# Zeroing the future in the exponentials on GpSimd in place of masking products on TensorE, with a new order

## The chip, the cores and the metric

The kernel runs on one core of one Trainium2 chip. The metric is the device time of one execution in microseconds (us). Before the change three runs gave 3096.76, 3098.86 and 3108.57 us; the median is 3098.86. The core has TensorE (matrix products; its weight loads are shown apart), VectorE, ScalarE, GpSimd, and SyncE, which issues DMAs. Each engine works through its own queue of instructions in the order written, and waits on semaphores for the others.

## The reference

Eight batches of 512 tokens with 256 features go through two decoder layers. The first layer has two quantised attentions (softmax rounded to 8 bits) and a gated feed-forward part. The second has an exact causal self-attention, an exact attention to the context, and a mixture of eight experts of which each token uses two. Cut to what matters here, with H = 16 heads of HD = 16 features:

```python
def _attn(q_in, k_in, v_in, wq, bq, wk, bk, wv, bv, wo, bo, causal):
    Q = (q_in @ wq + bq).reshape(Bq, Sq, H, HD)
    Kp = (k_in @ wk + bk).reshape(Bq, Sk, H, HD)
    V = (v_in @ wv + bv).reshape(Bq, Sk, H, HD)
    scores = jnp.einsum('bqhd,bkhd->bhqk', Q, Kp) / jnp.sqrt(jnp.float32(HD))
    if causal:
        mask = jnp.tril(jnp.ones((Sq, Sk), bool))
        scores = jnp.where(mask, scores, -jnp.inf)
    a = jax.nn.softmax(scores, axis=-1)
    o = jnp.einsum('bhqk,bkhd->bqhd', a, V).reshape(Bq, Sq, Dm)
    return o @ wo + bo
...
x = _layernorm(x + _attn(x, x, x, sa_wq, sa_bq, sa_wk, sa_bk, sa_wv, sa_bv, sa_wo, sa_bo, True), ln1_g, ln1_b)
x = _layernorm(x + _attn(x, encoder_output, encoder_output, ca_wq, ca_bq, ca_wk, ca_bk, ca_wv, ca_bv, ca_wo, ca_bo, False), ln2_g, ln2_b)
x = _layernorm(x + _moe(x, router_w, router_b, e_w1, e_b1, e_w2, e_b2), ln3_g, ln3_b)
```

## The kernel before

The transformer layers take the first 2500 us or so, the experts the rest. The work of the layers is cut into steps, each with a kind, a batch `B`, a stage `s` and a number `n`. Stages 0 and 1 are the quantised attentions, 2 the feed-forward part, 3 the causal and 4 the context attention, 5 and 6 norm and routing. `program_steps` says which step waits for which; `program_order` is a list scheduler that takes, among the steps that are able, the one with the lowest due time. The due times are a table of numbers (`DUE`, in units of 50 ns) that was found by a search; `TIMES` and `HOPS` hold assumed lengths. Every engine then walks the same order and emits the steps of its own kind, so the table sets the order on all engines. Batches overlap: while batch `B` is in its causal stage, the first quantised attention of the next one begins on the same engines.

The steps of an exact attention work on four groups of four heads, and each head on four tiles of 128 keys:

- `A` (TensorE, line 3341) makes scores with queries on the partitions, `am` (VectorE, line 3043) takes the largest of each row. In the causal stage each `A` tile has a masking product `hide_future` on its diagonal (line 3344). This one stays.
- `ms` (GpSimd), `MT` (TensorE) and `mt` (ScalarE) split the maxima in three parts and turn them into extra rows of the queries.
- `B` (TensorE, line 3363) makes the transposed scores, keys on the partitions, with the maximum already taken off by these rows. In the causal stage the diagonal 128x128 of each tile then gets the product `hide_future_t` (line 3366), which adds -1e30 where the key is later than the query. That is the triangle product. A `B` step holds two tiles, in the last group one in most batches.
- `E2` (ScalarE, lines 3194 and 3196) takes the exponential from PSUM into the buffer `ex` (named `big` in the profile).
- `AV2` (TensorE, line 3380) multiplies `ex` with the values, which have a column of ones for the row sums. For each pair of key tiles the first `AV2` waits for the last `E2` of that pair.
- `n1` (VectorE, line 3048), `n2` (GpSimd, line 2812) and `n3` turn and divide the sums.

The quantised attention beside it has the kinds `S` (TensorE, line 3310), `M` and `nb` (VectorE), `E` (ScalarE, line 3175), `R` and `RS` (VectorE), `Q` (GpSimd, line 2782, the quantising step), `T` (TensorE, line 3318, turns the probabilities), `ev` (VectorE, line 3035) and `AV` (TensorE, line 3330). GpSimd also does norms (`rs`, `xn`), gains and biases (`gb`, `bi`) and the splitting of queries and keys (`spk`, `spq`).

Where the scheduler sees TensorE without work for 400 ns or more and a bank is free, it puts in a filler product, kind `W` (line 3208), whose result nobody reads.

Of the kernel before, what the change touches and what calls it, by code (L numbers as in the profile page):

```python
# [15 lines left out]
P = 128  # L16
# [62 lines left out]
def place_taken(B):  # L79
# [24 lines left out]
    "rp": "places_ready", "own": "early_blocks_listed"}  # L104
# [194 lines left out]
    },  # L299
    ("LC", 1): {  # L300
        0: "840",
        1: "4263",
        2: "8985",
        3: "14569",
        4: "20189",
        5: "25802",
        6: "31390",
        7: "37024",
    },
# [3723 lines left out]
```

## Time and profile before

| | |
|---|---|
| runs, us | 3098.86 (median), 3096.76, 3108.57 |
| the profiled execution | 3101.93 us, its span 3100.2 us |
| TensorE busy | 92% of the span, mean granted clock 0.973 |
| VectorE, ScalarE, GpSimd busy | 69%, 63%, 48% |
| triangle products (line 3366) | 512 |
| fillers (line 3208) | 806 |
| quantising steps (line 2782) | 1024, 694 ns each |

The profile is of one execution. Spans on TensorE are modelled from start to end of a pipelined product, so that those of neighbours overlap; what a product takes from its neighbours is the distance between two starts. A row of waits names the engine's line that waited, what it waited for, the us in total, how many times, and the longest.

### The profile page before, as it was taken

The page shows a single profiled execution, that of the slowest core. Times are in us where ns is not written, and L with a number is a line of the kernel's source. Part 1 is how long each engine was busy: PE and PEld are TensorE (multiplying, and loading weights), DVE is VectorE, ACT ScalarE, POOL GpSimd, SP SyncE. Part 2 cuts the span into 40 slices and gives each one's busy share as a digit, 9 for nine tenths or more (in the row PEclk, how much of TensorE's full clock was granted, in tenths as well). Part 3 has the DMA queues.
Part 4 walks back from the last instruction along what each step waited for, and adds up shares of the span by engine and source line. Part 5 has one row for each costly group of instructions (what it writes and reads, how often), then busy time and mean ns, then how long its engine had stood idle before and what let it go on. Part 6 is the DMA issues. An engine that isn't in the chain of part 4 may idle for free. (4 is left out here: it accounts for less than half of the span.)

```text
span 3100.2 us, 58007 instructions
## 1 busy us (share of the span) xinstructions
PE 2863.0 (92%) x19140; PEld 1702.2 (55%) x19140; DVE 2145.4 (69%) x5111; ACT 1952.4 (63%) x4168; POOL 1486.9 (48%) x2258
## 2 busy tenths in 40 slices
PE   7999999999999999999899999998799899999991
PEld 3445453644454455445453554454445368999991
DVE  4897797879798788878897878798656722111115
ACT  4676667676767686868768676777455354444442
POOL 4665472666267445826672666375624522111115
PEclk9999999999999999999999999998999899999995
DMA  4001331333042204212231322132343259999995
GB/s 116 28 17 58 84 96 32 86 68 87 25 106 62 79 28 109 72 55 68 77 93 35 103 52 72 32 102 64 116 118 89 88 195 332 324 325 329 323 322 164
DMA packets 264462, 358.82 MB, mean 116 GB/s; under 512 B 30558, under 2 KB 235486, under 8 KB 257808
## 3 DMA queue, kind: packets, MB, share of 16 engines
q1 hardware_dynamic: 254960, 336.97, 36.4%
q0 software_dynamic: 6480, 17.58, 1.6%
q8 instruction: 139, 2.28, 0.3%
q10 hardware_dynamic: 2768, 1.06, 0.1%
q14 instruction: 115, 0.94, 0.1%
HBM read 292.55 MB, written 64.86 MB: 115 GB/s over the span
## 5 line engine op out<-in xcount | busy, mean ns | idle before, releaser
L3175 ACT ACTIVATE quant<-ps,nbias,sc 128x512 f32<-128x512 f32 x1024 | 790.0, 781 | 217.2 <-DVE nbias L3023 148.6
L2782 POOL TENSOR_SCALAR quant<-quant,rstep 128x512 f16<-128x512 f32 x1024 | 710.4, 694 | 434.0 <-DVE rstep L3029 263.7
L3043 DVE TENSOR_REDUCE m<-ps 128x1 f32<-128x512 f32 (+3 forms) x1024 | 557.2, 582 | 219.2 <-PE ps L3341 128.9
L3020 DVE TENSOR_REDUCE nmax_beside_scale<-ps 128x2 f32<-128x1024 f32 x512 | 622.2, 1215 | 66.9 <-PE ps L3310 64.6
L3035 DVE TENSOR_SCALAR big<-ps 128x1024 bf16<-128x1024 f16 x512 | 349.1, 682 | 47.1 <-PE ps L3318 44.0
L3739 ACT ACTIVATE hT<-moe_ps,expert_b 128x128 f32<-128x128 f32 x568 | 207.4, 367 | 271.3 <-PE moe_ps L3653 232.8
L3341 PE MATMUL ps<-kst,qst 96*128 96x512 bf16 (+3 forms) x1024 | 320.2, 349 | 49.8 <-DVE m L3043 19.9
L3318 PEld LDWEIGHTS ps<-id,quant 128*128 128x128 f16 x4096 | 255.3, 98 | 183.7 <-issue 109.5
L3318 PE MATMUL ps<-id,quant 128*128 128x128 f16 x4096 | 317.7, 221 | 27.0 <-DVE big L3035 16.4
L3194 ACT ACTIVATE big<-ps 128x256 f32<-128x256 f32 (+1 forms) x608 | 252.4, 472 | 93.3 <-PE ps L3366 60.2
L3934 DVE COPY words<-plain_rows 128x3 uint32 x71 | 12.0, 169 | 419.3 <-PE moe_ps L3705 419.3
L3363 PE MATMUL ps<-qst,kst 108*128 108x512 bf16 (+3 forms) x1024 | 283.5, 343 | 11.1 <-ACT big L3194 5.0
L3595 POOL DMA_INDIRECT rows_out<-yb,words x71 | 69.7, 982 | 438.0 <-DVE yb L3941 438.0
L3288 PE MATMUL ps<-xT,wring 128*128 128x512 f32 x512 | 257.2, 607 | 0.9 <-ACT xT L3090 0.3
L3341 PEld LDWEIGHTS ps<-kst,qst 96*128 96x128 bf16 x1024 | 96.8, 98 | 257.5 <-DVE m L3043 168.3
L3208 PE MATMUL ps<-idb 128*128 128x512 bf16 x806 | 224.9, 391 | 10.4 <-DVE parity L2822 7.3
L3380 PE MATMUL ps<-big,v_f 128*32 128x512 f32 (+3 forms) x2048 | 218.1, 524 | 3.5 <-ACT big L3194 3.2
L3196 ACT ACTIVATE big<-ps 128x1024 f32<-128x1024 f32 x208 | 201.5, 1024 | 25.3 <-PE ps L3363 20.0
L3310 PE MATMUL ps<-quant 32*128 32x512 bf16 x1024 | 191.1, 389 | 27.3 <-ACT quant L3175 22.2
L3175 ACT ACTIVATION_READ_ACCUMULATOR quant<-ps,nbias,sc 128x1 f32 x1024 | 209.9, 205 | 0.0
L3265 PE MATMUL ps<-xT,wring 128*128 128x512 f32 x384 | 200.1, 621 | 5.3 <-ACT kf L3136 2.5
L3183 ACT ACTIVATE qst<-ps 12x1024 bf16<-12x1024 bf16 x128 | 123.7, 1008 | 103.1 <-PE ps L3350 102.2
(295 smaller groups left out, 4797.4 us busy)
## 6 DMA issues: line engine op xcount, KB each, us to landing
e_w<-in_L_xattn_e_w_dram SPq DMA_DIRECT2D x70, 1024.0 KB, 7.5
quant<-in_L_xattn_e_w_dram SPq DMA_DIRECT2D x36, 1024.0 KB, 7.3
uT<-in_L_xattn_e_w_dram SPq DMA_DIRECT2D x36, 1024.0 KB
wring<-in_L_xattn_ff_w_dram SPq DMA_DIRECT2D x96, 256.0 KB, 2.9
parts<-parts_sb SPq DMA_DIRECT2D x64, 384.0 KB, 2.6
qst<-parts SPq DMA_DIRECT2D x32, 768.0 KB, 6.0
kst<-parts SPq DMA_DIRECT2D x32, 384.0 KB, 4.8
plain_rows<-rows_in SPq DMA_DIRECT2D x71, 140.0 KB, 2.6
```

The costliest lines, as they stand in the source:

```text
L2782: nc.gpsimd.tensor_scalar(pq[:, u % 2, h, :], probs[:, u % 2, h, :], rstep[:, u % 2, h:h + 1], HALF_ROUND, ALU.mult, ALU.add).then_inc(SIG ...
L3020: nc.vector.tensor_reduce(nmax[:, s, RING_AT[n % 2]:RING_AT[n % 2] + 2], ps[:, a:a + 2, :], AX.X, ALU.max, negate=True).then_inc(SIG["M"], 1)
L3035: nc.vector.tensor_scalar(probs_t[:, g % 2, 2 * p:2 * p + 2, :, t * P:(t + 1) * P], PT, -HALF_ROUND, WMAX, ALU.add, ALU.min).then_inc(SIG[ ...
L3043: nc.vector.tensor_reduce(m32[:, g % 2, t, h:h + 1], bank(("A", B, s, n))[:, 0:width], AX.X, ALU.max, negate=True).then_inc(SIG["am"], 1)
L3175: nc.scalar.activation(probs[:, u % 2, h, :], ps[:, BANKS[("S", B, s, u)][h], :], ACT.Exp, bias=nbias[:, u % 2, h:h + 1], scale=sc[:, s:s ...
L3194: last = nc.scalar.activation(ex[:, half, h, j, i0:N], ps[:, from_, i0:N], ACT.Exp, scale=SCALE)
L3208: nc.tensor.matmul(ps[:, BANKS[e][0], :], idb[:, :], idb[:, :].unsqueeze(1).broadcast_to([P, NT, P]), start=True, stop=True)
L3288: last = nc.tensor.matmul(bank(e), wt[:, k, (f % 2) * P:(f % 2 + 1) * P], xT[:, k, :], start=(k == 0), stop=(k == KT - 1))
L3318: last = nc.tensor.transpose(PT[:, h, j, :], pq[:, n % 2, h, j * P:(j + 1) * P], id16[:, :])
L3341: last = nc.tensor.matmul(bank(e)[:, 0:width], qst[0:PAIR_ROWS, head, t * P:(t + 1) * P], kst[0:PAIR_ROWS, head, 0:width], start=True, sto ...
L3363: last = nc.tensor.matmul(dst[:, i0:N], kst[0:rows_, head, jt * P:(jt + 1) * P], qst[0:rows_, head, i0:N], start=True, stop=not causal(s))
L3380: last = nc.tensor.matmul(OUTX[SLOT * h:SLOT * (h + 1), i0:N], v_f32[:, jt, SLOT * head:SLOT * (head + 1)], ex[:, half, h, j, i0:N], start ...
```

## The change

The second masking product is gone from `B`, and the constant `hide_future_t` with it. A new kind of step, `cs`, on GpSimd, follows each `E2` of the causal stage: for each tile that this `E2` wrote it runs one `affine_select` in place on the diagonal 128x128 of `ex`, which writes 0.0 where the key is later than the query. `AV2` of the causal stage waits for `cs` where it waited for `E2`. The assumed lengths of `B` and `cs` are set, and the whole table of due times is new.

```diff
@@ TIMES
+    ("cs", 1): (290, 300), ("cs", 2): (570, 585),
...
-    ("AV2", 4, 1): (902, 1065), ("AV2", 4, 2): (902, 1065), ("AV2", 4, 3): (995, 1065), ("B", 3, 0, (0, 1)): (500, 661),
+    ("AV2", 4, 1): (902, 1065), ("AV2", 4, 2): (902, 1065), ("AV2", 4, 3): (995, 1065), ("B", 3, 0, (0, 1)): (392, 553),
...
@@ DUE
     ("M", 0): {
...
-        3: "15502 67 43 42 85 42 38 37 150 38 56 121 26 58 32 70 49 51 65 40 41 56 47 53 39 45 39 39 53 45 28 69",
+        3: "15474 26 106 28 88 46 64 35 69 59 83 126 26 79 28 54 37 54 70 41 43 65 40 42 47 40 55 39 44 46 40 56",
...
@@ def program_steps
+                if s == 3:
+                    step("cs", B, s, n, ("E2", B, s, n))
             for j in range(NT):
                 n = NT * g + j
-                step("AV2", B, s, n, ("E2", B, s, last_b(B, s, g, j // 2)), ("dV", B, s, 1), n and ("AV2", B, s, n - 1),
+                step("AV2", B, s, n, ("cs" if s == 3 else "E2", B, s, last_b(B, s, g, j // 2)), ("dV", B, s, 1), n and ("AV2", B, s, n - 1),
...
@@ def transformer, the constants on GpSimd
-            nc.gpsimd.memset(hide_future_t[:, :], 0.0).then_inc(s_set, 1)
...
-            nc.gpsimd.affine_select(out=hide_future_t[:, :], in_=hide_future_t[:, :], compare_op=ALU.is_ge, fill=MASKED,
-                                    base=0, pattern=[[1, P]], channel_multiplier=-1).then_inc(s_set, 1)
...
@@ the steps on GpSimd
+                if kind == "cs":
+                    g, p, h, js = b_place(B, s, n)
+                    half = ex_half(B, s, g, p)
+                    after(pool, "E2", B, s, n)
+                    for j in js:
+                        i0 = lo(s, 2 * p + j)
+                        tile = ex[:, half, h, j, i0:i0 + P]
+                        last = nc.gpsimd.affine_select(out=tile, in_=tile, compare_op=ALU.is_ge, fill=0.0,
+                                                       base=0, pattern=[[1, P]], channel_multiplier=-1)
+                    last.then_inc(SIG["cs"], 1)
...
@@ the steps on TensorE
-                                                qst[0:rows_, head, i0:N], start=True, stop=not causal(s))
-                        if causal(s):
-                            last = nc.tensor.matmul(dst[:, i0:i0 + P], idb[:, :], hide_future_t[:, :], start=False, stop=True)
+                                                qst[0:rows_, head, i0:N], start=True, stop=True)
...
-                        after(pe, "E2", B, s, last_b(B, s, g, p))
+                        after(pe, "cs" if causal(s) else "E2", B, s, last_b(B, s, g, p))
```

Three places show what moves. The first is TensorE in the middle of batch 3's causal stage, where the maxima of the fourth group are turned (`idb,mparts`) and the second half of the stage begins. `big,v_f` are exact sums, `qst,kst` transposed scores, `quant` scores of the quantised attention, `idb` alone a filler. Before:

```order
2469 L3363 MATMUL ps<-qst,kst 128x128
2470 L3366 MATMUL ps<-hide_future_t,idb 128x128
2471 L3208 MATMUL ps<-idb 128x512
2472 L3350 MATMUL ps<-idb,mparts 12x128 x4
2473 L3310 MATMUL ps<-quant 128x512 x4
2474 L3380 MATMUL ps<-big,v_f 32x384 x4
2475 L3380 MATMUL ps<-big,v_f 32x256 x4
2476 L3380 MATMUL ps<-big,v_f 32x128 x4
2477 L3249 MATMUL ps<-id,xn 128x128 x4
2478 L3363 MATMUL ps<-qst,kst 128x512
2479 L3366 MATMUL ps<-hide_future_t,idb 128x128
2480 L3310 MATMUL ps<-quant 128x512 x4
```

and now:

```order
2284 L3229 MATMUL ps<-idb 128x512
2285 L3331 MATMUL ps<-quant 128x512 x4
2286 L3229 MATMUL ps<-idb 128x512 x2
2287 L3371 MATMUL ps<-idb,mparts 12x128 x4
2288 L3399 MATMUL ps<-big,v_f 32x512 x4
2289 L3399 MATMUL ps<-big,v_f 32x384 x4
2290 L3399 MATMUL ps<-big,v_f 32x256 x4
2291 L3399 MATMUL ps<-big,v_f 32x128 x4
2292 L3384 MATMUL ps<-qst,kst 128x512
2293 L3229 MATMUL ps<-idb 128x512
2294 L3331 MATMUL ps<-quant 128x512 x2
```

The products of line 3366 are gone from behind those of line 3363 (now 3384); the first exact sums of the third group (128x512) stand later, behind the turning; there are three fillers before that and one behind it, where there was one.

The second place is the end of the same stage on TensorE now, up to the last exact sums:

```order
2338 L3229 MATMUL ps<-idb 128x512
2339 L3384 MATMUL ps<-qst,kst 128x256
2340 L3331 MATMUL ps<-quant 128x512 x2
2341 L3229 MATMUL ps<-idb 128x512 x3
2342 L3331 MATMUL ps<-quant 128x512 x2
2343 L3384 MATMUL ps<-qst,kst 128x128
2344 L3229 MATMUL ps<-idb 128x512 x3
2345 L3399 MATMUL ps<-big,v_f 32x256 x4
2346 L3399 MATMUL ps<-big,v_f 32x128 x4
```

Between the last transposed scores and the last exact sums stand three fillers; before the change one pair of quantised scores stood there, with the fillers ahead of the scores.

The third place is GpSimd where the quantising steps (`quant<-quant,rstep`) of the next batch begin inside that stage. Before:

```order
503 L2812 TENSOR_TENSOR opack<-otr,sums 128x16x16
504 L2782 TENSOR_SCALAR quant<-quant,rstep 128x512 x6
505 L2747 TENSOR_SCALAR xn<-X,minus_mean,rstd 128x256 x3
506 L2782 TENSOR_SCALAR quant<-quant,rstep 128x512 x4
507 L2747 TENSOR_SCALAR xn<-X,minus_mean,rstd 128x256
508 L2782 TENSOR_SCALAR quant<-quant,rstep 128x512 x4
509 L2790 TENSOR_TENSOR kf<-kf,parts_sb 128x512
510 L2793 CAST parts_sb<-kf 128x512
```

and now:

```order
556 L2833 TENSOR_TENSOR opack<-otr,sums 128x16x16
557 L2795 AFFINE_SELECT big<-big 128x128
558 L2803 TENSOR_SCALAR quant<-quant,rstep 128x512 x4
559 L2758 TENSOR_SCALAR xn<-X,minus_mean,rstd 128x256 x3
560 L2795 AFFINE_SELECT big<-big 128x128 x2
561 L2803 TENSOR_SCALAR quant<-quant,rstep 128x512 x4
562 L2758 TENSOR_SCALAR xn<-X,minus_mean,rstd 128x256
563 L2795 AFFINE_SELECT big<-big 128x128
564 L2803 TENSOR_SCALAR quant<-quant,rstep 128x512 x2
565 L2795 AFFINE_SELECT big<-big 128x128
566 L2803 TENSOR_SCALAR quant<-quant,rstep 128x512 x4
567 L2811 TENSOR_TENSOR kf<-kf,parts_sb 128x512
```

The selections (line 2795) stand singly and in twos between the quantising steps. Over the whole program there are 512 of them on `ex`, and the fillers of TensorE are 841 in place of 806.

## Rows read from the trace of the kernel before

**Rows 1.** The page's busy us by engine (share of the span), and instructions.
```profile
PE 2863.0 (92%) x19140; PEld 1702.2 (55%) x19140; DVE 2145.4 (69%) x5111; ACT 1952.4 (63%) x4168; POOL 1486.9 (48%) x2258
```
**Rows 2.** Groups by shape: busy us, mean ns | idle us before, releaser.
```profile
L3208 PE MATMUL ps<-idb 128*128 128x512 bf16 x806 | 224.9, 391 | 10.4 <-DVE parity L2822 7.3 <-ACT xT L3090 1.6 <-DVE otr L3048 0.9
...
L3366 PE MATMUL ps<-hide_future_t,idb 128*128 128x128 bf16 x512 | 102.0, 222 | 0.0
...
L3366 PEld LDWEIGHTS ps<-hide_future_t,idb 128*128 128x128 bf16 x512 | 50.7, 99 | 5.0 <-issue 4.0
```
**Rows 3.** Busy time by stretch, eight causal stages; last columns clock, DMA share, GB/s.
```profile
core 0: us, PE busy (x) PEld busy (x) DVE busy (x) ACT busy (x) POOL busy (x), PEclk, DMA share, GB/s
...
914.00:977.00 63.00, 58.98 (x493) 30.52 (x492) 51.45 (x119) 54.57 (x132) 42.42 (x73) 1.00 0.25 65
1204.00:1269.00 65.00, 60.22 (x478) 31.16 (x476) 49.88 (x116) 53.36 (x129) 42.44 (x72) 0.92 0.18 49
...
sum 509.00, PE 468.51 PEld 247.75 DVE 401.24 ACT 411.64 POOL 316.87; mean PE 58.56 PEld 30.97 DVE 50.15 ACT 51.46 POOL 39.61
```
**Rows 4.** The same eight stretches, fillers (line 3208) alone.
```profile
sum 509.00, PE 33.45 PEld 9.93; mean PE 4.18 PEld 1.24
```
**Rows 5.** Busy time in the nine stretches outside, up to 2485 us.
```profile
sum 1976.00, PE 1853.13 PEld 957.95 DVE 1593.42 ACT 1277.54 POOL 1040.88; mean PE 205.90 PEld 106.44 DVE 177.05 ACT 141.95 POOL 115.65
```
**Rows 6.** Timeline of TensorE: start us, length us; triangle products and what follows.
```profile
1206.88 0.22 PE L3366 MATMUL ps<-hide_future_t,idb 128*128 128x128 bf16 x1
1206.93 0.33 PE L3363 MATMUL ps<-qst,kst 108*128 108x384 bf16 x1
...
1207.65 0.22 PE L3366 MATMUL ps<-hide_future_t,idb 128*128 128x128 bf16 x1
...
1207.71 0.33 PE L3363 MATMUL ps<-qst,kst 108*128 108x384 bf16 x1
...
1208.92 0.22 PE L3366 MATMUL ps<-hide_future_t,idb 128*128 128x128 bf16 x1
...
1208.98 0.22 PE L3363 MATMUL ps<-qst,kst 108*128 108x128 bf16 x1
```
**Rows 7.** Who waited for whom: us in total, times, longest us.
```profile
PEld ps L3318 <- POOL quant L2782: 56.4, 125, 1.2
...
ACT big L3194 <- PE ps L3366: 60.2, 80, 3.9
...
PE ps L3318 <- POOL quant L2782: 7.1, 21, 0.8
...
PE ps L3380 <- ACT big L3194: 3.2, 10, 0.8
```
**Rows 8.** Timeline of TensorE: twelve fillers in a row.
```profile
29.55 2.76 PE L3208 MATMUL ps<-idb 128*128 128x512 bf16 x12
...
36.98 0.38 PE L3208 MATMUL ps<-idb 128*128 128x512 bf16 x1
```
**Rows 9.** Timelines of three engines at the end of batch 3's causal stage.
```profile
1267.48 0.27 PE L3363 MATMUL ps<-qst,kst 108*128 108x256 bf16 x1 [0.19 <-ACT big L3194]
...
1267.64 0.81 PE L3208 MATMUL ps<-idb 128*128 128x512 bf16 x3
...
1269.15 0.86 PE L3380 MATMUL ps<-big,v_f 128*32 128x256 f32 x16
...
1268.82 0.28 ACT L3194 ACTIVATE big<-ps 128x128 f32<-128x128 f32 x1 [0.46 <-PE ps L3366]
...
1268.40 1.47 POOL L2782 TENSOR_SCALAR quant<-quant,rstep 128x512 f16<-128x512 f32 x2
```
**Rows 10.** Timeline of GpSimd in the preamble: two selections and the next.
```profile
5.40 0.29 POOL L2697 TENSOR_SCALAR_AFFINE_SELECT id<-id 128x128 f32<-128x128 f32 x1 [0.25 <-POOL v_f L2695]
5.65 0.29 POOL L2700 TENSOR_SCALAR_AFFINE_SELECT hide_future<-hide_future 128x128 bf16<-128x128 bf16 x1
```
**Rows 11.** Busy time in the last 25 us of that stage.
```profile
1244.00:1269.00 25.00, 22.90 (x151) 10.76 (x149) 18.92 (x46) 22.01 (x56) 19.42 (x28) 0.85 0.21 52
```

More of the change, by code:

```diff
@@ L301 @@
         0: "840",
[L302 to L308, printed above, removed]
+        1: "4207",
+        2: "8943",
+        3: "14563",
+        4: "20222",
+        5: "25893",
+        6: "31522",
+        7: "37172",
     },
     ("LC", 4): {
-        0: "6616",
-        1: "12275",
-        2: "17982",
-        3: "23487",
-        4: "29098",
-        5: "34698",
-        6: "40349",
-        7: "42681",
+        0: "6551",
+        1: "12226",
+        2: "17860",
+        3: "23506",
+        4: "29171",
+        5: "34798",
+        6: "40482",
+        7: "42833",
     },
     ("LR", 6): {
-        0: "41433",
-        1: "43091",
-        2: "43101",
-        3: "45697",
+        0: "41616",
+        1: "43171",
+        2: "43430",
+        3: "45931",
     },
@@ L613 @@
+        2: "14544 14",
+        3: "20204 13",
+        4: "25875 13",
+        5: "31503 13",
+        6: "37153 14",
+        7: "42812 15",
     },
     ("dT", 3): {
[L615 to L622 removed]
+        0: "5473 45",
+        1: "10859 44",
+        2: "16500 29",
+        3: "22179 13",
+        4: "27842 14",
+        5: "33449 17",
@@ L650 @@
-        5: "35762 268",
-        6: "41387 129",
-        7: "45892 127",
+        0: "7655 260",
+        1: "13260 305",
+        2: "18958 264",
+        3: "24558 328",
+        4: "30255 251",
+        5: "35905 401",
+        6: "41622 33",
+        7: "46152 153",
     },
@@ L742 @@
-        7: "42020 372",
+        0: "3578 382",
+        1: "7963 735",
+        2: "13649 669",
+        3: "19388 590",
+        4: "24974 675",
+        5: "30593 684",
+        6: "36198 729",
+        7: "42064 505",
     },
@@ L1199 @@
-        7: "46278 223",
+        0: "8315 225",
+        1: "13929 226",
+        2: "19580 225",
+        3: "25255 225",
+        4: "30873 226",
+        5: "36516 239",
+        6: "42871 115",
+        7: "46539 178",
     },
@@ L1258 @@
-        6: "34986 12",
-        7: "40645 12",
+        0: "2457 12",
+        1: "6850 12",
+        2: "12498 11",
+        3: "18129 12",
+        4: "23783 12",
+        5: "29436 12",
+        6: "35057 12",
+        7: "40763 12",
     },
     ("rL", 6): {
-        0: "42305",
-        1: "44731",
-        2: "45582",
-        3: "46040",
-        4: "39905",
-        5: "41250",
-        6: "46271",
+        0: "42471",
+        1: "44887",
+        2: "45805",
+        3: "46300",
+        4: "40029",
@@ L1285 @@
-        5: "40228 946",
-        6: "46172 31",
+        0: "41814 17",
+        1: "44574 255",
+        2: "45657 61",
+        3: "46120 118",
+        4: "39965 31",
+        5: "40358 904",
+        6: "46432 99",
     },
     ("ri", 6): {
-        0: "42417",
-        1: "44840",
-        2: "45776",
-        3: "46167",
-        4: "40193",
-        5: "41412",
-        6: "46387",
+        0: "42594",
+        1: "44993",
+        2: "46040",
+        3: "46428",
+        4: "40328",
+        5: "41488",
@@ L1314 @@
+        1: "44963",
+        2: "46010",
+        3: "46397",
+        4: "40154",
+        5: "41458",
+        6: "46617",
     },
     ("rp", 6): {
-        0: "42547",
-        1: "45401",
-        2: "45903",
-        3: "46241",
-        4: "41217",
-        5: "42204",
-        6: "46460",
+        0: "42725",
+        1: "45553",
+        2: "46164",
+        3: "46501",
+        4: "41364",
+        5: "42396",
+        6: "46721",
     },
@@ L1343 @@
+        1: "6359",
+        2: "12073",
+        3: "17685",
+        4: "23317",
+        5: "29042",
+        6: "34651",
+        7: "40360",
     },
     ("rs", 2): {
-        0: "4161",
-        1: "8878",
-        2: "14467",
-        3: "20082",
-        4: "25696",
-        5: "31283",
-        6: "36917",
-        7: "42548",
+        0: "4106",
+        1: "8836",
+        2: "14456",
+        3: "20115",
+        4: "25786",
+        5: "31415",
+        6: "37065",
+        7: "42725",
@@ L1371 @@
-        6: "45195",
+        0: "11892",
+        1: "17531",
+        2: "23343",
+        3: "28820",
+        4: "34470",
+        5: "40058",
+        6: "45325",
     },
     ("rx", 6): {
-        0: "42380",
-        1: "44796",
-        2: "45684",
-        3: "46131",
-        4: "40025",
-        5: "41309",
-        6: "46350",
+        0: "42558",
+        1: "44952",
+        2: "46004",
+        3: "46391",
+        4: "40149",
+        5: "41452",
+        6: "46611",
     },
     ("ry", 6): {
-        0: "42411",
```

1567 lines of the change are left out of this document (756 added, 811 removed), and 747 rows, old and new, of tables (DUE, ON, TIMES).

## The prediction

> **What bounds the kernel now.** I read the busy line first. TensorE has 2863.0 us of 3100.2, VectorE 2145.4, ScalarE 1952.4, GpSimd 1486.9 [rows 1]. Since a TensorE record lasts longer than the distance to the next start, and since TensorE also runs filler products (line 3208, 806 of them [rows 2]) where it would stand idle, 92% does not mean that all its time is work. So I read next the stretches in which the change acts: the eight causal stages, from the first to the last triangle product of each. They hold 509.0 us. In them TensorE is busy 468.5, ScalarE 411.6, VectorE 401.2, GpSimd 316.9 [rows 3]; the fillers inside them take 33.5 us [rows 4]. So within the stages TensorE idles 509.0 - 468.5 = 40.5 us. In the nine stretches outside, the same reading gives 1976.0 - 1853.1 = 122.9 us idle [rows 5]. TensorE is the closest to a bound in the stages, but ScalarE (81%) and VectorE (79%) are not far behind; in the second half of each stage the quantised attention of the next batch has begun, and there fillers and short waits turn up between its products (three fillers in a row and a wait of 0.19 us for ScalarE in [rows 9]). The last 600 us are the experts, bound by TensorE and by weight loading, and the change leaves their code alone.
>
> **The change part by part.**
> *512 triangle products go.* There are 64 in each of 8 stages. The group gives 102.0 us busy [rows 2], but that is 219 ns of pipeline time for each. What one takes from the stream is the distance to the next start: 1206.88 to 1206.93, 1207.65 to 1207.71, 1208.92 to 1208.98 [rows 6], so 0.05 to 0.06 us. 512 x 0.055 = 28.2 us. Their weight loads (50.7 us) lie under other products: TensorE's loader idled beside them only 5.0 us [rows 2]. Below nothing: ScalarE stood waiting for a triangle product for 60.2 us in 80 waits [rows 7], and would be released by the product ahead of it, 0.06 us earlier each time; that is the same time seen from the other side, and I don't count it again.
>
> *Fillers are added.* The order now holds 841 in place of 806. Twelve in a row last 2.76 us, with 0.38 us for the last one, so one costs (2.76 - 0.38) / 11 = 0.216 us [rows 8]. 35 x 0.216 = 7.6 us. More telling is where: counted in the order between the first shifted-score product and the last exact product of each causal stage, they go from 110 to 185, outside from 696 to 656. So 75 x 0.216 = 16.2 us of the 28.2 are filled up again at the very place from which they were taken, and outside the order is tighter by 8.6 us.
>
> *512 selections come to GpSimd.* The trace has the same operation on a 128x128 f32 tile in the preamble: 0.29 us, and the next starts 0.25 us later [rows 10]. 512 x 0.25 to 0.29 is 128 to 148 us; GpSimd's share in the stages goes from 317 us to 445 to 465 of 509, 87 to 91%. That is hidden as long as nobody waits for its queue. Two waits are possible.
>
> *First, the exact sums now wait for the selection, not for the exponential.* I compared, for each of the 64 pairs of exact sums, the end of the exponential that releases it with its start. The median distance is 1.1 us, more than one selection; in 18 it is under 0.6 us. Eight of these 18 are the last pairs of a stage, where it is 0.05 to 0.21 us: in batch 3 the exponential ends at 1268.82 + 0.28 = 1269.10 and the sums start at 1269.15 [rows 9]. There a selection of 0.29 us comes in between, and GpSimd was in a pair of quantising steps, 1268.40 to 1269.87 [rows 9], so behind that pair the delay is 1269.87 + 0.29 - 1269.10 = 1.06 us. From both sides: 0.3 us where the order puts the selection first, 1.1 us where it stands behind the pair. I take the upper, since a GpSimd at 90% seldom is free at the moment wanted: 8 x 1.1 = 8.8 us. The other ten: 10 x 0.35 (selection and handover) = 3.5 us. What is late next is the transposition of the sums on VectorE and then the projection.
>
> *Second, the quantising steps wait behind selections*, and with them the turning of the probabilities on TensorE. TensorE waited for them 7.1 us in 21 waits, the longest 0.8 us, its loader 56.4 us in 125 [rows 7]. Lower bound nothing (order and slack cover it). Upper bound: in the second half of batch 3's stage 15 selections stand between them in the new order, and 8 x 15 x 0.29 = 35 us if every one holds TensorE up. I take half as much again as the measured 7.1, so 3.5 us, as the rows say that the slack is mostly there.
>
> *The preamble* loses one fill and one selection on GpSimd, 0.2 to 0.5 us, in a stretch in which it waited for the statistics anyway: nothing.
>
> *The order* is new everywhere, so that part can't be priced from one row. What can be said is that fillers mark places where TensorE was expected to stand, and that trace idle went with them. If idle stays as it is, nothing is added; if it grows in proportion to the fillers, it is 40.5 x 185/110 - 40.5 = +27.6 us in the stages and 122.9 x 656/696 - 122.9 = -7.1 outside, +20.5 in all. The two waits above are my value between these ends (15.8 us).
>
> Sum: -28.2 + 7.6 + 8.8 + 3.5 + 3.5 = -4.8 us. The profiled execution took 3101.93 us (span 3100.2 and 1.7 around it), 3.1 above the median of 3098.86; so 3097.1 for a like execution and **3094 us** as a median.
>
> **The rivals.**
> *A. TensorE's saving comes through.* The stages' first halves have hardly a filler, so each product less is time less. For it: the order outside has 40 fillers fewer. Against: 75 more inside. It gives 3098.9 - 28.2 + 7.6 = 3078; with the idle outside falling too, 3071. Faster by 0.7 to 0.9%.
>
> *B. GpSimd's queue takes over (slower).* In the last 25 us of batch 3's stage GpSimd is busy 19.4 us [rows 11] and about 15 triangle tiles fall into it: 19.4 + 15 x 0.29 = 23.8 of 25. At that share the quantising steps are late, TensorE gets its probabilities late, and the stage stretches. If all 15 selections of a second half hold the quantised attention up, it is 35 us, and with the 12.3 us of late sums and 7.6 of fillers against the 28.2 saved, +27 us: 3126; with half of them +9, which is within the forecast's neighbourhood. It decides from about 30 of the 120 selections (28.2 - 7.6 - 12.3 = 8.3 us at 0.29 each). For it: the share, and that the selections are in-order with everything else on that engine. Against: TensorE's waits for GpSimd are small now.
>
> *C. The clock.* In the stages where the granted clock was 1.00 the stage took 63 us (914 to 977); with 0.92 it took 65 (1204 to 1269) [rows 3]. Fewer products and more short waits could let it drop to its lower level, 1.2 GHz, more often. At 2 us for each of 8 stages it adds 16 us to the forecast: 3110. The Trainium skill (TensorE: Matmul & The Clock Gate, Part 1) says that the throttled state is the default and activity lifts it, which speaks for this rival. By that rule, with less activity, every stage would go as the 0.92 one, and the sum would be the 3110 above; the trace agrees only in part, since of two stages with the same 64 products one kept 1.00.
>
> *D. It doesn't do what it says:* idle grows in proportion to the fillers, -20.6 + 20.5, no change, 3099. It lies within the forecast's own range.
>
> **How the numbers follow.** Forecast with D, 3084 to 3106: 0.42. A: 0.25. B: 0.25. C: 0.08. About 0.5% (15.5 us) is what a measurement of this kernel tells from no change. Faster, below 3083.4: A and a little of the forecast, 0.26. Slower, above 3114.4: nearly all of B and some of C, 0.28. Within: 0.46. The range has A at its low end and B at its upper, 3071 to 3126; beyond it lies what is better than A's best case and the heavier half of B.
>
> **What would show it.** GpSimd: a new group of 512 selections at 0.25 to 0.3 us and a busy time up by 128 to 150 us; if they take 0.4 or more, B. TensorE: the group of triangle products gone and fillers at 841; its busy time in the stages down by less than the 28 us. The exact sums: idle before them "by GpSimd" of some 10 us in place of 3.2 "by ScalarE" [rows 7]; if it is above 25, I mis-sized the handover. TensorE waiting for the quantising steps: 7.1 now, about 11 by my forecast, 30 and more by B. Each stage's length against 63 to 67 us: 61 to 64 for A, unchanged for the forecast, 68 and more for B. The forecast is wrong if the stretches outside the stages change by more than 10 us in all, since no term of mine puts anything there.

## The result, and the profile after

Twenty runs each on the same chips gave 3112.68 us for the changed kernel (3107.11 to 3119.21) and 3101.27 us for the kernel before (3096.76 to 3108.57). The ratio is 1.0036, with a 95% interval of 1.0028 to 1.0044: 11 us slower, 9 to 14. That is within the 0.5% taken above as "no change", and inside the whole range of 3071 to 3126, but above the 3084 to 3106 given to the forecast itself; the sum said -4.8 us and the sign is the other one. The change costs a little, and the question of the experiments is which of its parts does. Below, a ratio is turned into us at 3100.

The profiled execution took 3110.25 us, 8.3 more than that of before. The busy line, against [rows 1], and the two groups of the change, against [rows 2] (columns: busy us, mean ns | idle us before it, releaser):

```profile
PE 2860.1 (92%) x18663; PEld 1673.5 (54%) x18663; DVE 2145.0 (69%) x5111; ACT 1957.6 (63%) x4168; POOL 1616.2 (52%) x2768
...
L2795 POOL TENSOR_SCALAR_AFFINE_SELECT big<-big 128x128 f32<-128x128 f32 x512 | 134.4, 294 | 40.7 <-ACT big L3215 38.5
L3229 PE MATMUL ps<-idb 128*128 128x512 bf16 x841 | 237.8, 392 | 12.4 <-DVE parity L2843 6.9 <-DVE otr L3069 2.4 <-ACT xT L3111 1.7
```

GpSimd has 129 us more, as costed; the 512 selections take 294 ns each. TensorE has lost 512 products and is busy for 2.9 us less. The waits that the change could have made, against [rows 7] (us in total, times, longest):

```profile
ACT big L3215 <- PE ps L3384: 88.0, 122, 2.7
PEld ps L3339 <- POOL quant L2803: 70.9, 156, 1.2
POOL big L2795 <- ACT big L3215: 38.5, 49, 5.4
PEld ps L3399 <- POOL big L2795: 9.2, 15, 1.1
PE ps L3339 <- POOL quant L2803: 8.9, 22, 0.8
PE ps L3399 <- POOL big L2795: 2.0, 5, 0.5
```

TensorE waits 2.0 us in all for a selection, in 5 of 64 pairs, and its weight loader 9.2 in 15. For the quantising steps it waits 8.9 us where it waited 7.1. GpSimd itself waits for ScalarE before 49 selections: there it is early, not late. By this list the two waits that I priced are small, though the loader's waits leave room for doubt; a run without the selections is needed to settle it. ScalarE has to wait longer for TensorE (88.0 us for the transposed scores, 60.2 for the triangle products before).

Two of the eight causal stages, against [rows 3], and the sums over all eight and over the nine stretches outside, against [rows 3] and [rows 5]:

```profile
909.00:973.00 64.00, 57.58 (x428) 26.81 (x426) 50.39 (x120) 53.79 (x129) 56.12 (x131) 0.97 0.20 56
1199.00:1265.00 66.00, 57.08 (x423) 26.50 (x422) 50.30 (x119) 53.77 (x128) 56.89 (x133) 0.97 0.23 64
...
sum 515.00, PE 457.73 PEld 215.63 DVE 398.95 ACT 409.06 POOL 429.12; mean PE 57.22 PEld 26.95 DVE 49.87 ACT 51.13 POOL 53.64
...
sum 1970.00, PE 1852.82 PEld 958.30 DVE 1586.49 ACT 1277.73 POOL 1057.85; mean PE 205.87 PEld 106.48 DVE 176.28 ACT 141.97 POOL 117.54
```

These windows run from the first to the last transposed-score product of a stage, to the nearest microsecond. Read in the same close way, those of the kernel before hold 503 us (the 509 of [rows 3] are rounded outwards). The exact starts of the products, and of the last exact sums behind them, give this:

| us | before | after |
|---|---|---|
| eight stages, first to last transposed-score product | 501.7 | 513.7 |
| from there to the last exact sums, eight stage ends | 12.2 | 19.5 |
| all the rest, up to the first expert product that waits | 1995.5 | 1985.1 |
| that product's start | 2509.4 | 2518.3 |

From there to the end it is 590.8 us before and 590.1 after: the experts are as they were. The eight stages one by one were 63.9, 65.4, 61.4, 64.5, 62.7, 65.1, 72.6 and 46.1 us, and are 64.5, 64.6, 63.5, 65.7, 67.9, 67.2, 71.3 and 49.0. So the stages have grown by 12.0 and their ends by 7.3 us, although 512 products are gone from them, and 10.4 us come back outside. The last row, in the timeline (start us, length us; in brackets idle and releaser), first of before, then of after:

```profile
2509.39 0.41 PE L3643 MATMUL moe_ps<-id,plain_rows 128*128 128x128 f32 x2 [2.42 <-DVE credit L3798]
```
```profile
2518.27 0.41 PE L3662 MATMUL moe_ps<-id,plain_rows 128*128 128x128 f32 x2 [2.41 <-DVE credit L3817]
```

The growth of the ends looks at first like the price of the handover (exponential to selection to sums) that I had put at 8.8 us. The next runs show that it isn't.

### The profile page after: what moved, and what is told of

Same layout as the page of the kernel before. It is cut to its first block and busy times, and to the rows that moved or that the text cites. A ratio compares the mean times of both kernels' runs of the same rounds, so it can differ in the third digit from the quotient of the medians.

```text
span 3108.4 us, 57552 instructions
## 1 busy us (share of the span) xinstructions
PE 2860.1 (92%) x18663; PEld 1673.5 (54%) x18663; DVE 2145.0 (69%) x5111; ACT 1957.6 (63%) x4168; POOL 1616.2 (52%) x2768
## 3 DMA queue, kind: packets, MB, share of 16 engines
q10 hardware_dynamic: 2768, 1.06, 0.1%
## 5 line engine op out<-in xcount | busy, mean ns | idle before, releaser
L3362 PE MATMUL ps<-kst,qst 96*128 96x512 bf16 (+3 forms) x1024 | 328.1, 353 | 49.3 <-DVE m L3064 24.4
L3339 PE MATMUL ps<-id,quant 128*128 128x128 f16 x4096 | 320.8, 223 | 22.6 <-DVE big L3056 10.4
L3384 PE MATMUL ps<-qst,kst 108*128 108x512 bf16 (+3 forms) x1024 | 272.3, 344 | 14.8 <-ACT big L3215 6.2
L3309 PE MATMUL ps<-xT,wring 128*128 128x512 f32 x512 | 261.4, 605 | 0.6 <-ACT xT L3111 0.3
L3229 PE MATMUL ps<-idb 128*128 128x512 bf16 x841 | 237.8, 392 | 12.4 <-DVE parity L2843 6.9
L3286 PE MATMUL ps<-xT,wring 128*128 128x512 f32 x384 | 202.6, 625 | 7.3 <-ACT qf L3157 2.4
```

What stands on the lines that cost most here:

```text
L3229: nc.tensor.matmul(ps[:, BANKS[e][0], :], idb[:, :], idb[:, :].unsqueeze(1).broadcast_to([P, NT, P]), start=True, stop=True)
L3309: last = nc.tensor.matmul(bank(e), wt[:, k, (f % 2) * P:(f % 2 + 1) * P], xT[:, k, :], start=(k == 0), stop=(k == KT - 1))
L3339: last = nc.tensor.transpose(PT[:, h, j, :], pq[:, n % 2, h, j * P:(j + 1) * P], id16[:, :])
L3362: last = nc.tensor.matmul(bank(e)[:, 0:width], qst[0:PAIR_ROWS, head, t * P:(t + 1) * P], kst[0:PAIR_ROWS, head, 0:width], start=True, sto ...
L3384: last = nc.tensor.matmul(dst[:, i0:N], kst[0:rows_, head, jt * P:(jt + 1) * P], qst[0:rows_, head, i0:N], start=True, stop=True)
```

## The experiments

Theories: **O**, the new order costs, whatever is done in it; **G**, the selections cost, through GpSimd; **S**, the new table of due times is just a poorer find; **M**, an order that leaves room for a step between exponential and sums is bound to be slower; **K**, the lower granted clock costs; **F**, the added fillers lie on the path. Each kernel was timed against the kernel before on the same chip.

### The change taken apart: two orders, with and without each masking

Four kernels. The first and the last keep the order of before step for step, the two between them the new order. Selections without products in the order of before, each `cs` right behind its `E2`:

```diff
+    ORDER = [f for e in ORDER for f in ([e, ("cs",) + e[1:]] if e[0] == "E2" and e[2] == 3 else [e])]
-                            last = nc.tensor.matmul(dst[:, i0:i0 + P], idb[:, :], hide_future_t[:, :], start=False, stop=True)
-                        after(pe, "E2", B, s, last_b(B, s, g, p))
+                        after(pe, "cs" if causal(s) else "E2", B, s, last_b(B, s, g, p))
```

> The change's mechanism alone: selections on GpSimd, no triangle products, but the order (fillers too, 806) is word for word that of the kernel before, each selection step placed on GpSimd right behind the exponential step it follows. Theory O (the new order is what costs): TensorE's 512 x 0.055 = 28 us partly come through and nothing else is lost, 3080 to 3095 us, faster than before (3101) and 20 us or more faster than the changed kernel (3113). Theory G (the selections on GpSimd cost, as quantising steps and exact sums wait for its queue): 3105 to 3120, no faster than the changed kernel. If the order is only a better or worse fit to the same mechanism, G predicts even more here, since this order was not made for the selections.

The new order with the triangle products back behind each transposed score and no selections:

```diff
-                if kind == "cs":
+                if kind == "cs" and SELECT:
...
+                            last = nc.tensor.matmul(dst[:, i0:i0 + P], idb[:, :], hide_future_t[:, :], start=False, stop=True)
...
+                        after(pe, "E2", B, s, last_b(B, s, g, p))
```

> The new order alone: the changed kernel's order with its 841 fillers, but with the triangle products back on TensorE and no selections on GpSimd (the exact sums wait for the exponentials again). Theory O: the order carries the loss, so this is as slow as the changed kernel or slower, by up to the 28 us of products: 3115 to 3140. Theory G: without the selections the loss is gone, 3095 to 3108.

(`SELECT` is False.) The new order with neither, so that the transposed causal scores stay unmasked:

```diff
-                if kind == "cs":
+                if kind == "cs" and SELECT:
...
+                        after(pe, "E2", B, s, last_b(B, s, g, p))
```

> The changed kernel's order with neither triangle products nor selections: the future is not masked in the transposed scores at all, so the sums are not the reference's. Its distance to the changed kernel (3113) is what the selections cost in that order. Theory O: under 4 us, 3108 to 3113. Theory G: the loss of 11 us and more of the saving come back, 3085 to 3100.

The old order with neither (the same part left out):

```diff
-                        if causal(s):
-                            last = nc.tensor.matmul(dst[:, i0:i0 + P], idb[:, :], hide_future_t[:, :], start=False, stop=True)
```

> The kernel before's order and fillers with neither triangle products nor selections (the transposed scores are not masked). Its distance to the kernel before (3101) is what the 512 products cost in the order before. If TensorE's stream is the bound in the stages, nearly all of 28 us: 3073 to 3080. If fillers and waits take it up, as my prediction had it for the new order, 8 to 15 us: 3086 to 3093. Its distance to the run with selections in the old order is the selections' price there: theory O under 5 us, theory G 15 us or more.

Measured, as ratio to the kernel before with its 95% interval:

| | products | selections | neither |
|---|---|---|---|
| old order | 1 (before) | 1.0290 [1.0266, 1.0314], +90 us | 0.9962 [0.9950, 0.9975], -12 us |
| new order | 1.0081 [1.0062, 1.0100], +25 us | 1.0036 [1.0028, 1.0044], +11 us (after) | 1.0039 [1.0026, 1.0052], +12 us |

In the new order the selections cost nothing that shows: +11 against +12, -1 us with 5 to either side. There G falls. The 512 products are worth 12 us in the old order (4 to either side) and 13 in the new (7), not the 28.2 of my sum. And the new order alone costs 24 us (12 against -12, 6 to either side), with products on board 25. So -12 + 24 - 1 = +11: the change, added up. O stands for the new order. For the order of before neither theory had it: O gave 3080 to 3095 us and G 3105 to 3120 for the selections in it, and 3188.55 were measured. There the selections do cost, far more than G said.

What a product taken away gives shows in the stretches of the old order. All eight stages, then the fillers in them, with neither masking:

```profile
sum 490.00, PE 442.11 PEld 213.00 DVE 393.14 ACT 404.72 POOL 312.62; mean PE 55.26 PEld 26.63 DVE 49.14 ACT 50.59 POOL 39.08
...
sum 490.00, PE 31.56 PEld 9.24; mean PE 3.95 PEld 1.15
```

and the same two rows of the kernel before, read from first to last transposed-score product:

```profile
sum 503.00, PE 462.83 PEld 244.93 DVE 395.71 ACT 406.58 POOL 313.28; mean PE 57.85 PEld 30.62 DVE 49.46 ACT 50.82 POOL 39.16
...
sum 503.00, PE 31.34 PEld 9.13; mean PE 3.92 PEld 1.14
```

TensorE is busy 20.7 us less (462.8 to 442.1), but the stages are only 13 us shorter, and its idle time grows from 40.2 to 47.9. What the products leave free is partly time in which TensorE now waits for others. These are TensorE's waits in the eight stages, added up by the engine that ended them, for these two kernels and the one that comes next:

| TensorE's waits in the stages, us | for ScalarE | for VectorE | for GpSimd | idle in all |
|---|---|---|---|---|
| before | 24.9 | 3.5 | 3.7 | 40.2 |
| old order, neither | 29.8 | 3.7 | 6.7 | 47.9 |
| new order, neither | 36.9 | 9.2 | 4.0 | 58.4 |

ScalarE and GpSimd, whose work in a stage is unchanged, take back 4.9 and 3.0 us of what the products left.

And what the new order does, with neither masking on board either:

```profile
sum 513.00, PE 454.65 PEld 215.15 DVE 398.79 ACT 408.61 POOL 316.07; mean PE 56.83 PEld 26.89 DVE 49.85 ACT 51.08 POOL 39.51
...
sum 513.00, PE 43.92 PEld 13.65; mean PE 5.49 PEld 1.71
```

Against 490: 23 us. Busy time without fillers is the same (454.65 - 43.92 = 410.7, 442.11 - 31.56 = 410.6), so the same work is done. Fillers have 12.4 us more and idle time 10.5 (47.9 to 58.4); by the table above the added idle time stands before ScalarE (7.1 us) and VectorE (5.5), not before GpSimd. No selection is in either kernel. The stage ends are the order's as well: 12.0 us from the last transposed scores to the last exact sums in the old order, 19.2 in the new one, and 19.5 after the change, so the selections add 0.3 us there. The end of batch 6's causal stage shows it. Timeline of TensorE before:

```profile
2142.17 0.29 PE L3363 MATMUL ps<-qst,kst 108*128 108x128 bf16 x1
2142.25 0.31 PE L3366 MATMUL ps<-hide_future_t,idb 128*128 128x128 bf16 x1
2142.43 0.61 PE L3208 MATMUL ps<-idb 128*128 128x512 bf16 x1
2142.97 1.51 PE L3380 MATMUL ps<-big,v_f 128*32 128x256 f32 x16
```

after the change:

```profile
2147.47 0.27 PE L3384 MATMUL ps<-qst,kst 108*128 108x128 bf16 x1 [0.56 <-ACT big L3215]
2147.68 3.61 PE L3229 MATMUL ps<-idb 128*128 128x512 bf16 x10
2151.22 0.86 PE L3399 MATMUL ps<-big,v_f 128*32 128x256 f32 x16
```

and in the new order with neither masking:

```profile
2145.95 0.26 PE L3385 MATMUL ps<-qst,kst 108*128 108x128 bf16 x1 [0.57 <-ACT big L3216]
2146.13 3.57 PE L3230 MATMUL ps<-idb 128*128 128x512 bf16 x10
2149.63 0.86 PE L3400 MATMUL ps<-big,v_f 128*32 128x256 f32 x16
```

Where one filler stood between the last scores and the sums, ten stand now, and they stand there with no selection to wait for.

With the selections in the order of before, TensorE does stand at the exact sums (same columns as the waits above):

```profile
POOL big L2782 <- ACT big L3202: 108.1, 97, 6.3
PE ps L3386 <- POOL big L2782: 38.8, 33, 3.0
PEld ps L3386 <- POOL big L2782: 31.5, 22, 3.3
PE ps L3358 <- POOL mparts L2816: 28.5, 16, 4.9
PE ps L3326 <- POOL quant L2790: 16.4, 34, 1.3
```

GpSimd waits 108 us for exponentials, with everything else of its queue behind it, and TensorE 39 us for selections in 33 places. It also waits 28.5 us for the split maxima (`ms`) and 16.4 for the quantising steps, which are GpSimd's other steps; without selections in the same order these two are 4.4 and 7.9. The kernel takes +90 us against the kernel before and +101 against the same order without selections (3188.55 and 3087.68). Put into the order of before, which was not made for a step at this place, the selections cost 101 us; the order that was made for it costs 24 in itself.

### Is it GpSimd's queue, or the sums' place?

In the order of before a selection right behind its exponential blocks the quantising steps. The next kernel puts each selection as late in GpSimd's order as its sums allow, where the step ahead of it would have been anyway. `chosen_at` names the places:

```diff
-    ORDER = [f for e in ORDER for f in ([e, ("cs",) + e[1:]] if e[0] == "E2" and e[2] == 3 else [e])]
+    ORDER = [f for n, e in enumerate(ORDER + [None]) for f in chosen_at.get(n, []) + [e] if f]
```

> Selections in the order before, no triangle products, as in the run that took 3189 us, but each selection stands on GpSimd ahead of the first step that the scheduler starts after the exponential ends, not right behind the exponential's own place. If the 101 us of that run came from GpSimd standing blocked at a selection while quantising steps were ready behind it, most of it goes, 3095 to 3120. If they came from TensorE standing at exact sums that the order puts right behind the exponential, while GpSimd still has other work ahead of the selection, it stays at 3160 to 3190.

Measured 3172.87 us, 1.0241 [1.0225, 1.0257], +75. GpSimd's own waits for exponentials fell, TensorE's for the selections did not; its waits for the other two steps did:

```profile
POOL big L2793 <- ACT big L3213: 73.8, 50, 6.3
PE ps L3397 <- POOL big L2793: 53.3, 40, 2.9
PEld ps L3397 <- POOL big L2793: 34.8, 23, 3.3
PE ps L3369 <- POOL mparts L2827: 11.3, 10, 3.4
PE ps L3337 <- POOL quant L2801: 10.4, 27, 1.6
```

Later selections win 16 us of the 101 (3188.55 to 3172.87); some 85 stay. The expectation had this outcome as the one in which TensorE stands at sums that the order of before puts close behind the exponentials, and 53.3 us of waits in 40 places show it standing there. The queue isn't cleared, though: GpSimd still stands 73.8 us at selections. In the run before this one TensorE's waits for the split maxima and the quantising steps had been 32.6 us above those without selections (44.9 against 12.3), beside 38.8 at the sums; now they are 9.4 above. So both causes are there, the sums are the larger one here, and the 85 us aren't divided between them.

### Is the new table only a poorer find?

Two kernels with tables of due times that were searched on, both in the same way and for the same time, against the lengths that the kernel's scheduler assumes: the changed kernel, and the kernel before. Each diff is the table and its unit:

```diff
-DUE_UNIT = 50
+DUE_UNIT = 1
```

> The changed kernel with another table of due times, searched further from its own by 50 minutes of random shifts against the kernel's own scheduler, and kept where the scheduled end came earlier; 768 fillers in place of 841. Everything that is computed is the changed kernel's. Theory S (the changed kernel's table is just a poor one; a selection mechanism has no cost of its own beyond the order): at least the loss comes back, 3060 to 3090, faster than the kernel before. Theory M (an order that leaves room for the selections is bound to be slower, by the delay between the exponentials and the exact sums): no better than 3105, whatever the table.

> The control for it: the kernel before, triangle products and all, with its table searched further by the same program for the same time; 733 fillers in place of 806. Theory S: the table of the kernel before was a good one, so there is little left, and the two searched kernels end within 10 us of each other or the one with selections ahead by the 12 us of its products. Theory M: this one is ahead of the one with selections by 15 us or more at equal search. If both gain 20 us and more over their starting tables, neither table was near its best, and the comparison of the two mechanisms in the change was a comparison of two tables.

The changed kernel with the new table took 3119.72 us, 1.0079 [1.0060, 1.0099]: 13 us more than after, not less. The kernel before with its new table took 3104.7 us, 1.0011 [1.0001, 1.0022]. Searched alike, the two stand 0.0068 apart, 21 us. S falls in this form: more search against the assumed lengths brings neither nearer.

What the schedulers themselves expect can be had by running `program_order` of each kernel. By its assumed lengths the last step ends at 2387.5 us in the kernel before and at 2403.8 in the changed one, 16 us later although the products are gone from it; after the search the two ends are 2338.9 and 2358.9, 20 us apart. So between the two orders the assumed ends had the sign right and nearly the size (11 and 21 us were measured). Within one kernel they didn't: the searched tables end 49 and 45 us earlier by the assumed lengths, and took 3 and 13 us longer. A lower assumed end need not be a lower time, and some 10 us between two tables may be chance; this case's 11 us are of that size. What is less open to chance is taken from the next pair. Both orders again, with neither masking in them:

```diff
-                if kind == "cs":
+                if kind == "cs" and False:
...
-                        if causal(s):
-                            last = nc.tensor.matmul(dst[:, i0:i0 + P], idb[:, :], hide_future_t[:, :], start=False, stop=True)
```

> The further searched order that was made for selections (3120 with them), with neither selections nor triangle products; the transposed scores are not masked. Theory M (the order that leaves room carries the cost, the selections themselves none): within 6 us of the run with selections, 3112 to 3122. Theory G here: 10 us or more below it.

> The further searched order that was made for triangle products (3105 with them), with neither products nor selections; not masked. It is the second pair of the first experiment: if 512 products cost 8 to 15 us again, it ends at 3090 to 3097, and against the other searched order without masking it shows what room for the selections costs at equal search: theory M 15 to 30 us, theory S under 5 us.

Measured 3121.42 us, 1.0066 [1.0052, 1.0080], for the order with room, and 3094.26 us, 0.9987 [0.9978, 0.9996], for the one without. The order with room costs 0.0079, 24 us with 5 to either side: the same figure from a second pair of tables. The selections again cost nothing that shows (1.0079 against 1.0066, 4 us with 7 to either side), and the products 7 us with 4 to either side. The two orders differ in the same way as the first pair: by `program_order` 133 fillers stand in the stages of the one with room and 63 in the other, against 185 and 110. M is supported by both pairs of orders. It isn't proved: the second pair was searched on from the first, and another search might find an order with room that costs less.

### Fillers and the clock

The mean granted clock over all runs fell from 0.974 to 0.970. The changed kernel without the 185 fillers inside the stages (all else in place):

```diff
+    opens = {("B", B, 3, 0): 1 for B in range(NBATCH)} | {("AV2", B, 3, NT * NG - 1): -1 for B in range(NBATCH)}
...
+    for e in ORDER:
+        inside += opens.get(e, 0)
+        if not (inside and e[0] == "W"):
+            kept_steps.append(e)
```

> The changed kernel without the 185 fillers that stand within its causal stages (656 stay outside). If fillers take time from the path, up to 185 x 0.216 = 40 us of TensorE's stream goes and the kernel is 10 to 30 us faster than the changed one (3113), and the 75 fillers more were part of the order's cost. If they only fill time in which TensorE waits, and hold its clock, it is the same or slower: 3113 to 3135, with more of the stages at the lower granted clock.

Measured 3129.81 us, 1.0102 [1.0086, 1.0118]: 20 us slower than with them.

```profile
core 0: 3125.7 us, clock 0.958
```

The other way, more fillers and no other step moved, in the kernel before (1123 in place of 806) and in the changed one (1207 in place of 841):

```diff
-WARM_GAP = 400
+WARM_GAP = 250
```

> The kernel before with the gap from which the scheduler puts in a filler lowered from 400 to 250 ns: 1123 fillers in place of 806, every other step in the same place on every engine. Theory K (short waits between products let the clock drop, and part of the cost of an order is time at 1.2 GHz): the mean granted clock rises from 0.974 towards 0.98 and the kernel gains 5 to 15 us, 3087 to 3097. Theory F (fillers sit on TensorE's path): 317 x 0.216 = 68 us more work, of which a part is paid, 3105 to 3140.

> The same in the changed kernel: 1207 fillers in place of 841, nothing else moved. Theory K: its clock, 0.970, is the lower one, so it gains more than the kernel before does, 8 to 20 us, to 3093 to 3105, and the distance between the two kernels shrinks. If the distance of 11 us stays, the clock is no part of what the change cost. Theory F: 3118 to 3150.

Measured 3101.8 us, 1.0009 [1.0000, 1.0018], and 3116.99 us, 1.0056 [1.0042, 1.0070]. The profiled runs, before's first:

```profile
core 0: 3098.7 us, clock 0.977
```
```profile
core 0: 3115.4 us, clock 0.975
```

The clock rose in both, from the 0.973 and 0.970 of the kernels without the added fillers, and the time didn't fall: +3 us, and +6 against after. Both lie between what K and F had expected (3087 to 3097 and 3105 to 3140 for the first, 3093 to 3105 and 3118 to 3150 for the second). F, that taking the fillers out of the stages would win, falls: without them it is slower. But that run takes all 185 out and lowers the clock with them, so what the 75 added ones cost at an unchanged clock isn't shown. Nor do the runs with more fillers part K from F, since a gain by the clock and a cost of the fillers could cancel. K, that the lower clock is what costs 11 us, falls by other runs. In the changed kernel with more fillers the mean over its runs is 0.9756, the kernel before beside it on the same chip has 0.9748, and it is still 0.56% slower. And the two searched orders with neither masking have the same mean clock over their runs, 0.9700 and 0.9702, and stand 24 us apart.

## Why the prediction was wrong, point by point

The sum had -28.2 us for the products and +23.4 for all the rest (7.6 + 8.8 + 3.5 + 3.5). Measured, the products gave -12 and the rest was +23.

- **The products, -28.2 us: mis-sized, and this is the step that turned the sign.** They did lie on the path. But the pitch of 0.055 us from [rows 6] is what one takes from a stream that never waits. Measured, all 512 gave 12 us, 13 and 7 (three pairs of kernels), 0.014 to 0.025 us each. I had the numbers against it: 40.5 us of idle time in the stages and ScalarE at 81%. Perfetto Trace Analysis in the Trainium skill (Identifying the Most-Contended Engine) says that the busy share of products is no measure of how close TensorE is to its limit, since they are pipelined; the trace agrees: 102.0 us of busy time in [rows 2] were worth 12.
- **The order: named, bounded well, and then filled with the wrong cause.** I called it the part that no row prices, put 7.6 us of fillers and between 0 and +20.5 us of idle time on it, and in the sum let the two waits for GpSimd (15.8 us) stand for the latter. Measured, the new order costs 24 us in itself, inside the 7.6 to 28.1 of those bounds, and the selections -1 (5 to either side). That 23.4 and 23 are so near each other is luck: two thirds of the 23.4 were for waits that cost nothing. The direction was in the evidence: fillers from 110 to 185 in the stages. The scheduler puts one where it expects TensorE to stand, so 75 more say that the stages will have more holes. The holes cost 12.4 us of fillers and 10.5 of idle time in the stages, and 7.2 at the stage ends. The kernels' own assumed ends, 16 us apart, would have told the sign beforehand.
- **The late sums, 8.8 + 3.5 us: the handover costs, but not as I built it.** In batch 3 the exponential ends at 1265.42, the selection runs from 1265.48 to 1265.77, and the sums start at 1265.83, in these rows of after:

```profile
1265.14 0.28 ACT L3215 ACTIVATE big<-ps 128x128 f32<-128x128 f32 x1 [0.40 <-PE ps L3384]
1265.48 0.29 POOL L2795 TENSOR_SCALAR_AFFINE_SELECT big<-big 128x128 f32<-128x128 f32 x1 [0.38 <-ACT big L3215]
1265.72 0.61 POOL L2814 CAST parts_sb<-kf 128x512 bf16<-128x512 f32 x1
1265.83 0.86 PE L3399 MATMUL ps<-big,v_f 128*32 128x256 f32 x16
```

  From the end of the exponential to the end of the selection that is 0.35 us, not 1.06, and 0.41 to the start of the sums: GpSimd was free, not in a pair of quantising steps. I had read GpSimd's place from the old order, in which that pair stood there, although the selection's place is in the new one. Over all, the selections add 0.3 us at the stage ends and -1 ± 5 us in the whole, and TensorE's idle time before the sums "by GpSimd" is 2.0 us, not some 10.
- **The quantising steps, +3.5 us: right as a wait, but not seen in the time.** TensorE's waits for them are 7.1 us before, 5.4 in the new order without selections and 8.9 with them, so the selections add 3.5; the whole kernel shows -1 ± 5 us for them.
- **The costs of operations hold:** 294 ns for a selection, 129 us more on GpSimd, 841 fillers.
- **Rival A** fell with the products' size and the order's price. **Rival B**, which had the sign right, had the wrong mechanism: in the last 25 us of batch 3's stage, against [rows 11], GpSimd is busy 21.2, and all over the kernel TensorE waits 2.0 us for its selections.

```profile
1241.00:1266.00 25.00, 20.40 (x140) 8.88 (x142) 18.61 (x50) 21.22 (x55) 21.18 (x40) 0.97 0.25 59
```

  For the selections put into the old order, where they cost 101 us, a waiting queue is a part of the cause (32.6 us of added waits for GpSimd's other steps), beside the waits at the sums. **Rival D**, that idle time grows with the fillers, had the right mechanism with too large a size: idle time in the stages grew by 17.1 us (40.2 to 57.3), not by 27.6. I let it end at no change because I set it against 20.6 us of saving that weren't there. With 12 us for the products, 7.6 of fillers and its +20.5 it gives +16, where 11 was measured.
- **Rival C, the clock.** The two stages with 1.00 and 0.92 in [rows 3] have 0.97 each after; the mean over all fell by 0.004. TensorE: Matmul & The Clock Gate, Part 1, in the Trainium skill has activity lift the clock. The trace agrees in both directions, 0.958 without the 185 fillers and 0.977 with 317 more. But the time followed only when the clock fell, and two orders at the same clock (0.9700 and 0.9702) are 24 us apart, so the clock wasn't what the change paid with.
- **"Wrong if the stretches outside change by more than 10 us"**: they changed by -10.4, just beyond it. The new order trades: 28 us more in the stages and their ends (with neither masking: 490.5 to 511.3 and 12.0 to 19.2), less outside.

What stays open. That the new order costs 24 us is shown; that the room for one step is the reason is argued from two pairs of orders, of which the second grew out of the first. Fillers, idle time and longer ends are where it is spent, not why. The split by cause isn't settled: in the profiled executions the two orders without masking differ by 12.3 us (3093.4 and 3105.7), half of what their medians do, so the trace's shares can't be taken for shares of 24. And whether a table searched with lengths and waits of the chip, not the assumed ones, would find a faster order for the selections was not tried. No kernel with the whole computation beat the one before.

## What to carry to other kernels

Price work taken off the busiest engine below its pitch where that engine also waits: here, with 8% idle time and a neighbour at 81%, less than half came out. When a step moves from beside the path to between producer and consumer, price the order that the schedule must take for it and not only the step: here the step cost nothing, the new order 24 us, and the step in the old order 101. A count of fillers before and after, by place, and the scheduler's own assumed end are forecasts of where and how long the engine will stand, and belong in the sum. When a new order is part of a change, run the new order without the new work first, since it tells the two apart in one run.

## What I had not expected of the hardware

- Filler products earned their place: 185 fewer cost 20 us and lowered the mean granted clock from 0.970 to 0.958. More of them won nothing here: 317 and 366 more lifted it to 0.977 and 0.975 and brought +3 and +6 us.
- What an order costs stands in the list of waits under engines whose work hasn't changed. In the new order idle time grew by 10.5 us in the stages with no new step in it, before ScalarE (7.1 us more) and VectorE (5.5); TensorE's waits for the new step were 2.0 us when it was there. Fillers hide more of it: in batch 3, three of them count as busy up to 0.08 us before the last sums, though nobody needs them:

```profile
1264.94 0.81 PE L3229 MATMUL ps<-idb 128*128 128x512 bf16 x3
```
- In-place selections on a 128x128 f32 tile run at one in 0.25 us when they follow each other: four took 1.03 us.

```profile
2143.88 1.03 POOL L2795 TENSOR_SCALAR_AFFINE_SELECT big<-big 128x128 f32<-128x128 f32 x4
```
